# Layer 0 one-hot rows of tiles 4 to 7: GpSimd, one value per instruction, in place of VectorE

**Profiler page.** The page is one execution under the profiler, slowest core; times in us unless marked ns, Lnnn a source line. Parts: engine busy times, 40 slices in busy tenths (PEclk is TensorE's granted clock), DMA queues, the critical chain, the costliest instruction groups (busy, mean ns, idle before and its releaser), DMA issues.

```text
span 1034.9 us, 19091 instructions
## 1 busy us (share of the span) xinstructions
PE 970.6 (94%) x6617; PEld 784.0 (76%) x6617; DVE 753.9 (73%) x1640; ACT 716.0 (69%) x1555; POOL 336.0 (32%) x476
## 2 busy tenths in 40 slices
PE   6898885679999999999999999999999999999977
PEld 3576663468888888888888888888888888888754
DVE  8877876657777777776777777777777777777774
ACT  4678696656777777677777777777777777767642
POOL 3313111352223343633335353222353533232000
PEclk9878898699999999999999999999999999999998
DMA  5000003221221112113111221121112112211000
GB/s 127 2 2 1 2 2 116 65 54 43 55 74 43 43 44 76 43 43 88 46 43 43 60 76 43 47 81 43 43 43 77 43 43 49 53 43 44 17 1 20
DMA packets 32899, 48.63 MB, mean 47 GB/s; under 512 B 5920, under 2 KB 26912, under 8 KB 32800
## 3 DMA queue, kind: packets, MB, share of 16 engines
q1 hardware_dynamic: 32800, 47.37, 17.5%
HBM read 12.10 MB, written 0.52 MB: 12 GB/s over the span
## 4 chain that ended last, share of the span: by engine, by line
PE 82%; DVE 9%; ACT 5%; issue 3%; DMA 1%; SPq 0%; POOL 0%; DVEq 0%; ACTq 0%; POOLq 0%
PE PS L1006 19%; PE PS L989 11%; PE PS L1018 10%; PE PS L1026 9%; PE PS L1019 9%; PE PS L991 4%; PE PS L1035 3%; PE PS L919 2%; PE PS L921 2%; PE PS L920 2%; PE PS L655 2%; ACT P L1169 2%; PE PS L730 2%; PE PS L966 1%; PE PS L717 1%
## 5 line engine op out<-in xcount | busy, mean ns | idle before, releaser
L1826 DVE TENSOR_TENSOR PL<-PS,PH 123x512 fp32r<-123x512 f32 (+1 forms) x416 | 283.9, 690 | 187.4 <-ACT PH L1350 184.6
L1350 ACT ACTIVATE PH<-PS 123x512 fp32r<-123x512 f32 (+1 forms) x416 | 245.9, 600 | 213.7 <-PE PS L1006 213.7
L1006 PEld LDWEIGHTS PS<-ident,PU 128*123 128x123 f32 (+1 forms) x1664 | 236.5, 185 | 53.4 <-issue 23.9
L1006 PE MATMUL PS<-ident,PU 128*123 128x128 f32 (+1 forms) x1664 | 260.6, 279 | 2.1 <-ACT PU L1340 1.0
L1814 DVE TENSOR_REDUCE negpart<-PS 128x1 f32<-128x804 f32 x256 | 242.0, 987 | 12.1 <-PE PS L991 10.7
L1340 ACT ACTIVATE PU<-PS,negmax 128x804 f32<-128x804 f32 (+1 forms) x256 | 234.9, 927 | 13.4 <-DVE negmax L1817 13.3
L1026 PE MATMUL PS<-PL,CNH 123*128 123x512 f32 (+1 forms) x416 | 192.2, 462 | 0.0
L989 PE MATMUL PS<-KN,QN 64*128 64x402 f32 x768 | 175.2, 361 | 3.3 <-DMA QX<-QN 1.8
L991 PE MATMUL PS<-KX,QX 64*128 64x402 f32 x768 | 174.4, 360 | 0.0
L1018 PE MATMUL PS<-PH,CNH 123*128 123x512 f32 (+1 forms) x416 | 169.9, 408 | 0.3 <-ACT OS L1356 0.3
L989 PEld LDWEIGHTS PS<-KN,QN 64*128 64x128 f32 x768 | 131.9, 186 | 45.7 <-issue 36.8
(11 more groups left out here) (182 smaller groups left out, 1230.6 us busy)
## 6 DMA issues: line engine op xcount, KB each, us to landing
KX<-KN SPq DMA_DIRECT2D x128, 201.0 KB, 3.1
QX<-QN SPq DMA_DIRECT2D x64, 128.0 KB, 2.3
RAW<-in_ctxN SPq DMA_DIRECT2D x4, 832.0 KB, 4.7
RAW<-in_ctxT SPq DMA_DIRECT2D x4, 804.0 KB, 4.6
AT<-in_keys SPq DMA_DIRECT2D x2, 256.0 KB, 3.5
X<-in_x SPq DMA_DIRECT2D x1, 512.0 KB, 5.0
W<-in_w SPq DMA_DIRECT2D x2, 256.0 KB, 4.3
wkraw<-in_wk SPq DMA_DIRECT2D x1, 512.0 KB, 4.2
```

The costliest lines, as they stand in the source:

```text
L1006: last = pe.transpose(PS[0:m, 4 + n % 2, u * P:(u + 1) * P], PU[:, i % 2, u, kt * TK:kt * TK + m], ident[:, :])
L1350: a.activation(PH[0:m, n % 2, :], PS[0:m, 4 + n % 2, :], ACT.Copy).then_inc(s_ph, 1)
L1826: v.tensor_tensor(PL[0:m, n % 2, :], PS[0:m, 4 + n % 2, :], PH[0:m, n % 2, :].bitcast(F32), ALU.subtract).then_inc(s_pl, 1)
```

**Starting point.**

| what | value |
|---|---|
| median of 3 runs | 1032.23 us |
| profiled execution, its own time | 1036.72 us |
| its span in the trace | 1034.9 us |
| TensorE busy (matmul) | 970.6 us, 94% |
| VectorE busy | 753.9 us, 73% |
| ScalarE busy | 716.0 us, 69% |
| GpSimd busy | 336.0 us, 32% |
| tile 2 of layer 0 | 67.48 to 85.94 us |
| tile 4 of layer 0 | 101.90 to 121.42 us |

**Task.**

```python
q = (x_q @ W_q.T).reshape(b, nq, H, HD)                      # nq 256, H 16, HD 8
c_kv = x_kv @ W_kv_down.T
c_sel = c_kv[jnp.arange(b)[:, None, None], indices]          # 64 picks, values 0 to 255
kv = (c_sel @ W_kv_up.T).reshape(b, nq, K, 2, H, HD)
k = kv[:, :, :, 0]; v = kv[:, :, :, 1]
scores = jnp.einsum('bqhd,bqkhd->bqkh', q, k) * SCALE
attn = jax.nn.softmax(scores, axis=2)
out = jnp.einsum('bqkh,bqkhd->bqhd', attn, v).reshape(b, nq, d)
return out @ W_out.T
```

**Patch.** VectorE still makes the one-hot rows of tiles 0 to 3. Those of tiles 4 to 7 come from GpSimd: 32 instructions for the high values and 8 for the low ones, each comparing 256 picks with one constant. Half of the high values come before the masked queries of tile 2, everything else before those of tile 3. TensorE waits for them once, at the counts of tile 4.

```diff
--- before.py
+++ after.py
@@ -247,7 +247,7 @@
         s_wkr, s_wqr, s_wsp = (sem(n) for n in ("wk_loaded", "wq_loaded", "weights_spread"))
         s_pk, s_pf, s_hl, s_oh, s_ri, s_rm = (sem(n) for n in (
             "picks_loaded", "picks_split", "high_low_ready", "onehots_ready", "ramp_counted", "ramp_ready"))
-        s_ext0 = sem("first_counts_packed")
+        s_ext0, s_ohl = sem("first_counts_packed"), sem("later_onehots_ready")
         s_cnt, s_ext, s_ct, s_c1, s_log, s_nv, s_mask = (sem(n) for n in (
             "counts_ready", "counts_packed", "counts_turned", "count1_ready", "log_ready", "never_ready",
             "mask_ready"))
@@ -537,6 +537,15 @@
             pool.wait_ge(s_ri, 1)
             pool.tensor_copy(ramp[:, :, :], ramp_i).then_inc(s_rm, 1)
 
+            def late_highs(a):
+
+                return pool.tensor_scalar(A[:, 2 * QUADS:, a, :],
+                                          high[:, 2 * P:].rearrange("p (s g) -> p s g", g=HIGHS), float(a),
+                                          None, ALU.is_equal)
+
+            def late_lows(b):
+                return pool.tensor_scalar(Bm[:, b, 2 * P:], low[:, 2 * P:], float(b), None, ALU.is_equal)
+
             def spread_weights(dst, raw):
 
                 return pool.tensor_copy(
@@ -550,7 +559,16 @@
             spread_weights(wq, wqr).then_inc(s_wsp, 1)
             mask_queries(0)
             mask_queries(1)
-            for t in range(2, NT):
+            pool.wait_ge(s_hl, 2)
+            for a in range(HIGHS // 2):
+                late_highs(a)
+            mask_queries(2)
+            for a in range(HIGHS // 2, HIGHS):
+                late_highs(a)
+            for b in range(LOWS):
+                last = late_lows(b)
+            last.then_inc(s_ohl, 1)
+            for t in range(3, NT):
                 mask_queries(t)
             def low_weights(part):
                 cols = slice(PAIRS * P // 2 * part, PAIRS * P // 2 * (part + 1))
@@ -645,8 +663,10 @@
             def fill_counts(t, f, bank):
 
                 n = FILLS * t + f
-                if t % 2 == 0:
+                if t in (0, 2):
                     pe.wait_ge(s_oh, QUADS * (t // 2 + 1))
+                elif t == 4:
+                    pe.wait_ge(s_ohl, 1)
                 if n >= 2:
                     pe.wait_ge(s_ext, n - 1)
                 rows, cols = slice(PICK * (t % 2), PICK * (t % 2) + PICK), slice(t // 2 * P, t // 2 * P + P)
@@ -1573,8 +1593,8 @@
                     if t and hp == 5:
                         add0(t - 1)
                     later_split(t, hp)
-                    if t % 2 == 0 and t + 2 < NT and hp in (2, 4, 6, 7):
-                        one_hots(t // 2 + 1, (2, 4, 6, 7).index(hp))
+                    if t == 0 and hp in (2, 4, 6, 7):
+                        one_hots(1, (2, 4, 6, 7).index(hp))
                     if (t, hp) == (FLAG_TILE, 3):
                         find_range()
                     if (t, hp) == (FLAG_TILE, 7):
```

**After the run.** The kernel needs nearly the same time, 0.31% less.

The changed kernel takes 1028.68 us (median of 16 runs, 1027.14 to 1030.70), the kernel before 1032.26 us beside it (16 runs). The ratio is 0.9969, with a 95% interval from 0.9959 to 0.9979: the change saves 3.2 us, 2.2 to 4.2. The profiled execution took 1029.43 us with a span of 1027.6 us.

What follows compares the result with a forecast made beforehand. The prediction took layer 0's loop through scores, maximum, exponent and transposes, with VectorE's one-hot work on the path, as the bound. Relief of 6 us less 1.5 gives 4.5: 1032.2 - 4.5 = 1027.7 us, range 1022 to 1033.

Steps and rivals of the forecast that it cites:

- VectorE is on the path in tiles 2 and 4, and a relief of 6 us: Layer 0: extra one-hot work stands between the maxima; removing it gains 2.5 us in tile 2, 3.5 in tile 4.
- 40 GpSimd instructions of 0.40 us, 16 us in all: On GpSimd: 40 new instructions of 256 elements, priced by its cast at 0.40 us, about 16 us put into idle time.
- The first 16 fall into idle time of tile 0: GpSimd, waiting 77.5 us for scores before masked queries, runs the first 16 in tile 0, the other 24 in tile 1.
- 1.5 us taken off because GpSimd's new instructions delay some of VectorE's: Tiles 0 and 1: GpSimd's new instructions delay some VectorE instructions, as masked queries do; 1.5 us off the gain.
- The way to slower: At 1.13 us per GpSimd instruction, tile 3's masked queries come 4 us late, VectorE loses 6 x 0.84 us; about 1035 us.
- The total: End of layer 0 moves by 4.5 us and all that follows waits for it: 1027.7 us, from 1032.2.

**Why the prediction was right in its total and wrong in the price and the cost of GpSimd's work.**

The main cause of the gain is the relief of VectorE in tiles 2 and 4. With GpSimd's instructions left out, so that only VectorE's work was removed, the kernel took 1024.63 us, 0.9931 of the kernel before (7.1 us less, 5.6 to 8.7). With GpSimd's instructions in place and VectorE making the same rows again, tiles 2 and 4 were back at 19.6 and 20.4 us and the kernel took 1037.62 us. The measured change keeps 3.2 of the 7.1 us, because GpSimd's new work gives some 3.9 us back (about 2 to 6 by the intervals of the two runs). In the traces tile 0 takes 3.1 us longer with that work than without it, most of it through a collision of GpSimd with VectorE at the tile's end.

- **VectorE is on the path in tiles 2 and 4, and a relief of 6 us.** Right in the mechanism, a little high in the size. Tile 2 fell from 18.5 and 18.8 us (two traces of before) to 16.3, predicted 2.5 us; tile 4 from 19.5 and 19.6 to 16.7, predicted 3.5 us: together 5.0 and 5.4 us. The yardstick for tile 2, tile 3's 15.96 us, was itself a stretch at a granted clock of 0.83; at 1.00 it takes 14.3 us, so the agreement there is partly luck.
- **40 GpSimd instructions of 0.40 us, 16 us in all.** Wrong. The cast from which it was taken has the same 256 elements, but a comparison with a constant takes 0.88 us, and the 40 take 35.0 us.
- **The first 16 fall into idle time of tile 0.** They began in idle time, at 28.6 us. At 0.40 us each they would have ended at about 35 us, ahead of the masked queries of tile 2, which started at 37.1 and 39.2 us in the two traces of before; at 0.95 us each they lasted until 43.8 us. The masked queries came behind them, and met VectorE's last one-hot pair, of tiles 2 and 3, and the mask of tile 1. The three took 3.5 us instead of 1.25, and TensorE was busy 1.81 of 4 us.
- **1.5 us taken off because GpSimd's new instructions delay some of VectorE's.** Wrong, and of the terms of the sum this is the one that failed most: the cost is 3.9 us, and it comes another way. The new instructions themselves stretch a VectorE instruction by about 0.2 us or not at all; the masked queries that they push back stretch three at that place by 0.56 to 0.84 us. It is one collision at the end of tile 0, not a tax on each instruction: the first 16 alone, ahead of the masked queries, kept the whole cost (1029.56 us), the last 24 alone, behind them, had almost none (1025.39 us). About 2.25 us are the stretched instructions themselves. Tile 1 was a further 1.3 us longer: after the stall TensorE was granted 0.57 and 0.50 of its clock from 50 to 58 us, against 0.89 and 0.68 in the run without the 40 instructions. How much of that is owed to the stall and how much to chance stays open, since tile 1 took 19.3 and 17.6 us in two traces of the unchanged kernel, and 17.8 us behind the same stall where VectorE made all rows as well.
- **The way to slower: masked queries of tile 3 late, and VectorE losing 0.84 us per collision.** At 0.88 us an instruction it came nearly true on GpSimd, but the masked queries of tile 3 were done at 74.5 us, and TensorE did not wait for them. A collision cost 0.84 us twice and 0.56 us once, three instead of six in tile 0's last steps.
- **The total.** 1027.7 us was forecast, 1028.68 measured: a gain of 4.5 against 3.2 us. That it came so near is partly luck. The cost was set 2.4 us too low, and the tiles show a relief 0.6 to 1.0 us below the forecast. What makes up for it is time that nobody forecast: from the first count of tile 6 on, the changed kernel took 897.3 us and the two traces of before 899.0 and 899.3. The relief does not explain it, since the kernel in which VectorE makes all rows as well took 897.7 us there; the cause stays open.

The masked queries had met one-hot parts before the change as well: in the second trace of before two of these took 0.94 and 1.12 us, from 39.80 us on. But TensorE was busy 6.00 of the 6 us from 36 to 42 us. What the change did was to move the collision to a place where TensorE ran out of work, busy 1.81 of the 4 us from 46 to 50 us.

VectorE's instructions with two SBUF operands stretch beside a masked query, the one-hot part from 0.28 to 1.12 us and the mask from 0.42 to 1.26. The maximum, which reads its scores from PSUM and only the mask from SBUF, stays at 0.41 to 0.42 us. The Trainium skill, "SBUF — State Buffer", section "Who interferes with whom", says that a VectorE instruction with two SBUF inputs contends with a GpSimd instruction that reads SBUF, and one with at most one such input outside the two-port modes does not. For these three instructions the traces agree. A copy and a count instruction with one SBUF input each stretched as well, from 0.23 to 0.97 us and from 0.29 to 1.12; no run here shows in which mode they ran.

**What to carry to other kernels.**

When work moves to an idle engine, place it by what that engine must do next, not by its idle total: an instruction in a strict order delays the one behind it, and the delayed one may collide with another engine at a worse place than before. Take its price from the same operation on that engine; another operation on as many elements was off by a factor of 2.2 here. A gain of a few microseconds is best read in the tiles that keep their length between two traces of the unchanged kernel.

**What the runs showed of the hardware that was not expected.**

- GpSimd's comparison of 256 bf16 values with a constant took 0.85 us at the median, its cast of 256 fp32 values 0.40 us. The Trainium skill, "GPSIMD Engine Reference", section "Engine selection", rates one-input work there as roughly line-rate; that does not fit this comparison, and the measurement decides.
- For its 0.85 us, that comparison hardly holds up VectorE: the low one-hot part went from 0.28 to 0.48 us beside it and the copy from 0.23 to 0.43, a loss of 0.20 us, while a masked query (1.04 us at the median, 1.49 at most) costs such instructions 0.74 to 0.84 us. What the comparison does in the rest of its time was not measured.
